# Half of the copies of turned probabilities in the media attention go to ScalarE instead of VectorE

### What is the reference?

```python
qn = layernorm(x, ln_q_g, ln_q_b)
q = qn @ Wq * scale
kv = media @ Wkv
k, v = jnp.split(kv, 2, axis=-1)
q, k, v = (split_heads(q), split_heads(k), split_heads(v))
sim = jnp.einsum('bhid,bhjd->bhij', q, k)
sim = jnp.where(media_mask[:, None, None, :], sim, neg_inf)
attn = jax.nn.softmax(sim, axis=-1)
out = jnp.einsum('bhij,bhjd->bhid', attn, v)
```

### What was edited?

In the T steps of the media attention, units 1 and 3 (the second and the fourth) are copied out of PSUM by ScalarE, in its own sequence at the place where the step stood. Units 0 and 2 stay with VectorE. Buffers, banks and the list of steps are the same.

```diff
@@ ScalarE, attention()
                 if stage == "V" and a == "media" and n == 0:
                     evacuate(w, "media.pv.0", m.o2T[:, 0:4, :].rearrange("p c t -> p (c t)"))
+                if stage == "T" and a == "media" and n % 2:
+                    b = wait_filled(act, w, f"media.pT.{n}")
+                    if n >= 2:
+                        wait_filled(act, w, "media.pv.0")
+                    nc.scalar.copy(m.pT[:, n % 2, :], b[:, :]).then_inc(gone(w, f"media.pT.{n}"), 1)
@@ VectorE, attention()
-                if stage == "T" and a == "media":
+                if stage == "T" and a == "media" and n % 2 == 0:
                     b = wait_filled(dve, w, f"media.pT.{n}")
                     if n >= 2:
                         wait_filled(dve, w, "media.pv.0")
                     nc.vector.tensor_copy(m.pT[:, n % 2, :], b[:, :]).then_inc(gone(w, f"media.pT.{n}"), 1)
```

### What does the profiler show before the change?

The page is one execution under the profiler, slowest core; times in us unless marked ns, Lnnn a source line. Parts: engine busy times, 40 slices in busy tenths (PEclk is TensorE's granted clock), DMA queues, the critical chain, the costliest instruction groups (busy, mean ns, idle before and its releaser), DMA issues.

```text
span 685.5 us, 11462 instructions
## 1 busy us (share of the span) xinstructions
PE 614.9 (90%) x4306; PEld 476.6 (70%) x4306; DVE 355.4 (52%) x885; ACT 321.5 (47%) x1041; POOL 77.5 (11%) x171
## 2 busy tenths in 40 slices
PE   3987795998899998989899999999999998999794
PEld 1664673865777676657686877878887877897572
DVE  2767846468644884664535534445335453424312
ACT  2565820467522773752245325654444475254222
POOL 2000000000010001000101201312201232100200
PEclk9998997999999999989999999999999999999586
DMA  8600000000000000120100040000000000000000
GB/s 292 222 0 1 1 1 0 2 1 0 3 1 0 1 3 0 42 98 1 63 1 1 16 170 1 9 1 1 1 9 16 1 1 1 1 9 1 1 0 23
DMA packets 12979, 17.11 MB, mean 25 GB/s; under 512 B 1432, under 2 KB 10751, under 8 KB 12799
## 3 DMA queue, kind: packets, MB, share of 16 engines
q1 hardware_dynamic: 12238, 14.67, 6.4%
q10 hardware_dynamic: 688, 1.72, 0.6%
HBM read 15.35 MB, written 1.05 MB: 24 GB/s over the span
## 4 chain that ended last, share of the span: by engine, by line
PE 76%; DVE 11%; ACT 8%; issue 3%; DMA 1%; POOL 1%; SPq 0%; POOLq 0%; ACTq 0%; DVEq 0%
PE bank L942 28%; PE bank L1104 12%; PE bank L950 12%; PE bank L933 9%; PE bank L1113 6%; PE bank L977 3%; ACT pr L526 3%; PE bank L1009 3%; DVE mx L703 2%; DVE pT L722 1%; ACT g L536 1%; PE bank L984 1%; PE bank L959 1%; ACT pT L517 1%; DMA tt_i<-in_types_T 1%
## 5 line engine op out<-in xcount | busy, mean ns | idle before, releaser
L942 PE MATMUL bank<-w_ring,g 128*128 128x256 f32 (+1 forms) x544 | 157.8, 443 | 4.9 <-ACT g L536 2.1
L942 PEld LDWEIGHTS bank<-w_ring,g 128*128 128x128 f32 x544 | 105.8, 201 | 44.1 <-issue 31.1
L526 ACT ACTIVATE pr<-bank,mx 128x128 f32<-128x128 f32 x384 | 118.3, 386 | 33.5 <-DVE mx L703 33.0
L490 ACT ACTIVATE g<-bank 128x256 f32<-128x256 f32 (+2 forms) x136 | 56.3, 430 | 138.7 <-PE bank L933 60.5
L1104 PE MATMUL bank<-g,w_ring 128*128 128x128 f32 x768 | 89.2, 276 | 1.2 <-ACT g L536 1.2
L1104 PEld LDWEIGHTS bank<-g,w_ring 128*128 128x128 f32 x768 | 87.2, 192 | 3.0 <-issue 2.3
L933 PE MATMUL bank<-cst,g 128*128 128x128 f32 (+1 forms) x280 | 52.7, 295 | 31.2 <-DVE g L758 17.2
L703 DVE TENSOR_REDUCE mx<-bank 128x4 f32<-128x512 f32 x96 | 64.2, 683 | 26.4 <-PE bank L984 15.1
L933 PE MATMUL bank<-cst,pr 128*128 128x128 f32 x384 | 59.6, 285 | 9.1 <-ACT pr L526 4.8
L933 PEld LDWEIGHTS bank<-cst,g 128*128 128x128 f32 (+1 forms) x280 | 34.5, 145 | 46.8 <-issue 29.8
L454 POOL TENSOR_SCALAR vare<-var 128x1 f32<-128x1 f32 x56 | 10.9, 195 | 483.8 <-ACT g L505 400.4
(11 more groups left out here) (123 smaller groups left out, 753.6 us busy)
## 6 DMA issues: line engine op xcount, KB each, us to landing
w_ring<-in_L_xattn_W SPq DMA_DIRECT2D x2, 1024.0 KB, 8.8
x<-in_x SPq DMA_DIRECT2D x8, 128.0 KB, 4.8
w_ring<-in_L_xattn_W_gate SPq DMA_DIRECT2D x2, 512.0 KB, 4.4
w_ring<-in_L_xattn_Wkv SPq DMA_DIRECT2D x1, 1024.0 KB, 7.0
w_ring<-in_L_xattn_Wq SPq DMA_DIRECT2D x1, 1024.0 KB, 5.0
w_ring<-in_L_xattn_Wo SPq DMA_DIRECT2D x1, 1024.0 KB, 5.5
out<-x SPq DMA_DIRECT2D x8, 128.0 KB, 1.7
w_ring<-in_L_xattn_v_qkv ACTq DMA_DIRECT2D x1, 768.0 KB, 4.5
```

The costliest lines, as they stand in the source:

```text
L490: nc.scalar.activation(to, of(b), func, **kw).then_inc(gone(w, name), 1)
L526: i = nc.scalar.activation(m.pr[:, n % 2, h * P:(h + 1) * P], b[:, h * P:(h + 1) * P], exp, bias=m.mx[:, n % 3, h:h + 1], **kw)
L942: i = mm(b[:, 0:width], stationary, moving, start=k == 0, stop=k == len(pairs) - 1)
```

### How fast was the old version?

| | before |
|---|---|
| median of 3 runs | 682.97 us (681.65 to 683.76) |
| the profiled execution's own time | 687.33 us |
| its span | 685.5 us |
| TensorE busy (matmul) | 614.9 us, 90% |
| VectorE busy | 355.4 us, 52% |
| ScalarE busy | 321.5 us, 47% |
| GpSimd busy | 77.5 us, 11% |
| TensorE on the chain that ended last | 76% |

### Did it help?

Change in run time: +1.4%.

| | before | after |
|---|---|---|
| median, same chip | 682.75 us (681.65 to 683.76, 4 runs) | 693.3 us (692.51 to 693.75, 4 runs) |
| the profiled execution's own time | 687.33 us | 692.94 us |
| its span | 685.5 us | 691.1 us |
| TensorE busy | 614.9 us | 612.3 us |
| VectorE busy | 355.4 us | 345.5 us |

The changed kernel is slower: the ratio is 1.0139, with a 95% interval of 1.0104 to 1.0173. The two medians alone are 10.6 us apart, a ratio of 1.0155; against the 684.22 us that the kernel before took in 31 later runs, the changed kernel's 693.3 us is 9.1 us more, a ratio of 1.0133. The spans of the two profiles differ by only 5.6 us, because the profiled execution of before took 4.6 us more than its median. A part of that can be seen: from 636 to about 652 us, its TensorE ran at half the clock.

A forecast was written before the change was run, and what follows sets the result against it. The prediction took TensorE to bound the kernel where the change acts. It summed 682.97 us - 0.1 (shorter copy) - 0.5 (earlier maxima) + 1.0 (order on ScalarE) = 683.4 us, with a range of 680.6 to 687.0 us.

The forecast's parts named there:

- TensorE bounds the stretch and the engines' totals are small change: From 367 to 630 us TensorE is busy 256.16 of 263 us; VectorE loses 11.0 us, ScalarE gains about 9.7 us.
- the copy is not slower on ScalarE: Each moved 128x512 copy of the probabilities: 0.60 to 0.61 us on ScalarE, against 688 ns on VectorE.
- 1 us for sixteen copies in a fixed order: In ScalarE's program order, other rows' exponentials and the moved copies delay each other; mostly slack, adding 1.0 us.
- a shorter copy at the last unit: At 647.42 us, last row, ScalarE is free and the copy is about 0.08 us shorter; counted as 0.1 us gained.
- earlier maxima: VectorE, relieved of 16 copies, makes its maxima a little earlier; counted as 0.5 us gained.
- The slack: From 367 to 630 us ScalarE idles half the time; most delays between its copies and exponentials were to fall there.
- the place of which the prediction said that a copy moved there helps little or nothing: At 566.52 us TensorE waited for three copies queued on VectorE; ScalarE is in a long burst of exponentials there.
- few waits before, so few after: TensorE waited only 2.1 us for these copies in the whole run, in two places, so little is on the path.
- The forecast for the other side: Around 550 to 575 us, without VectorE's queue, copy waits and part of 3.4 us normalisation waits vanish: 679.9 us; faster by over 0.3%: 0.20.

### Why was the prediction wrong?

**The cause.** The kernel became slower, by 10.6 us, because ScalarE's fixed sequence of steps had six of the sixteen copies at places where they make TensorE wait. The places came from steps in which ScalarE had had nothing to do. Some came behind a step that waits for a bank which TensorE fills later, some ahead of copies whose banks had long been full. With all sixteen copies still on ScalarE, but eleven of them at other places in its sequence, the kernel took 1.0018 times as long as before (0.9987 to 1.005), against 1.0139 for the change as it was made. With only the six given back to VectorE the ratio was 0.9985 (0.9954 to 1.0015).

**Right: TensorE bounds the stretch and the engines' totals are small change.** The prediction had TensorE busy for 256.16 of the 263 us from 367 to 630 us (its rows add up to 256.15, and VectorE's to 117.92 and not 117.93), and took the 11.0 us that VectorE loses and the 9.7 us that ScalarE gains for work off the path. By the two profiles VectorE lost 9.9 us of busy time (355.4 to 345.5) and ScalarE gained 7.2 us (321.5 to 328.7). With 16 useless copies of 631 ns added to ScalarE at the same places, 10.1 us in all, the kernel took 0.9985 times as long as before. The load is not the cause.

**Right: the copy is not slower on ScalarE.** It was forecast at 0.60 to 0.61 us and took 585 ns in the median, against 688 ns on VectorE. The Trainium skill ("Trainium Architecture — The Big Picture", section "The five engines, in one table") calls VectorE up to about 3 times as fast per element in simple arithmetic; for this float32 copy out of PSUM the trace has it slower, and the measurement decides.

**Wrong: 1 us for sixteen copies in a fixed order.** The sum was 682.97 us, less 0.1 us for a shorter copy at the last unit and 0.5 us for earlier maxima, and 1.0 us more for the order. The prediction named the mechanism, exponentials and copies of other rows standing behind a copy that waits in program order, and the copy behind them, and said that most of it falls into slack, 1 us in all. That step failed in its size, by a factor of seven. Compared instruction by instruction with the kernel that has the six copies back on VectorE, TensorE lost 1.22, 1.13, 1.41, 1.34, 0.80 and 1.10 us at six places, 7.0 us together.

The slack was taken from ScalarE's idle share of about half. But the idle time of an engine that walks a fixed list can't be used for a step further down the list. In the kernel before, about 288 of the 364 us in which ScalarE was idle ended when TensorE filled the bank that it was waiting for. In the changed kernel ScalarE stood idle for 2.84 us with a filled bank of probabilities waiting, since another row's transposes, which TensorE makes later, came first in its list; at the same place it had stood idle for 2.85 us before the change. So it went at three of the places, behind a bank filled later (1.15, 1.05 and 1.04 us of TensorE's waiting). At two, the copy came too early and held back banks that had been full before; with the waits alone and no copy on ScalarE these two were seen again, 1.12 and 0.78 us (1.61 and 1.27 us in the changed kernel, 0.2 us or less before). At one, the copy stood behind exponentials, 1.86 us of waiting instead of 1.07 us; this is the place of which the prediction said that a copy moved there helps little or nothing.

Of the two small gains in the sum, the first is in the trace: at the last unit TensorE's wait went from 0.99 to 0.88 us. No run shows the 0.5 us of earlier maxima; with ten copies on ScalarE at places that cost nothing, the ratio was 0.9985 (0.9954 to 1.0015).

**Wrong: few waits before, so few after.** That TensorE waited only 2.1 us for these copies when VectorE made them was taken for a measure of how little they are on the path. It says that VectorE's list had them in time. It says nothing of another engine's list. TensorE was busy for 256.15 of 263 us there, so there was no idle time of its own to hide a new wait in, and each wait of about 1 us came out in the time in full.

**Missing: the clock.** The sum had no term for it. In the changed kernel, TensorE's granted clock fell from 1.00 to 0.50 between 580 and 581 us and was back at 584 us: 32 matmuls took 5.44 us, where they took 3.81 us in the profile before, 1.63 us more. The full rate is 2.4 GHz, the lower level 1.2 GHz. In the 20 us up to these matmuls TensorE had been busy for 14.97 us, and for 17.02 us up to the same matmuls before. In four kernels TensorE waited at least half a microsecond longer around 565 us than before: the changed one, the one with ten of ScalarE's copies at other places, the one in which ScalarE only waited, and the one with a single copy on ScalarE. All four had such a fall between 565 and 586 us in their profile; the kernel before and the three others had none there. It fits all eight that the waits bring the falls on, but each of them is one execution. The Trainium skill ("TensorE: Matmul & The Clock Gate", section "Part 1: The HAM clock gate") describes a gate that sets the clock by how busy TensorE has been; these profiles agree with it.

**The forecast for the other side** (faster, since VectorE's queue delayed maxima and copies) did not come about: TensorE's waits for the copies went from 2.1 to 6.0 us, and those for GpSimd's normalisation from 3.4 to 5.0 us. The latter were also 4.9 us in the kernel with useless copies and 5.0 us in the one with six copies back, which had no loss, so that they are not part of the cause.

**What stays open.** Up to the last matmuls the comparison with the kernel that has six copies back gives 9.1 us of loss (they begin at 685.33 and 674.87 us, 10.46 us apart, less 1.37 us before the first wait), of which 7.0 us are the waits, 1.63 us the clock, and about 0.5 us not assigned. The medians differ by 10.6 us, or 9.1 us against the later runs of the kernel before. What is left can't be assigned: the kernel before alone ranged from 681.65 to 690.36 us, with a mean granted clock from 0.968 down to 0.952.

### What carries over to other kernels?

Before moving a step to another engine, write down what stands just before and just behind it in that engine's fixed order, and compare each with the order in which the producer fills the buffers: a step behind one that is filled later, or ahead of one that was filled earlier, is a possible new wait, whatever the engine's idle share. Where the producer is the bound and is busy for 97% of the time, such a wait cost its full length here. If the order can be changed, change it together with the engine, and test the load by itself with a useless copy: here that separated the two in one run.

### What was not expected of the hardware?

A wait in a dense stretch can be followed by a loss greater than its length. With ten copies moved to other places in ScalarE's sequence, TensorE was busy for only 0.66 of 3 us at 563 us and then ran for 6 us at a granted clock of 0.50; through this it fell back by 3.0 us more (4.87 us behind the kernel with six copies back on VectorE at the next product, and 1.83 us at this one). With one copy alone on ScalarE, a wait of 1.72 us, 0.65 us longer than before, was followed by two falls, at 565 and at 575 us, through which it fell back by 3.3 us more. Nor is a fall always tied to the change: the kernel before had one in its profiled execution from about 636 us, and its runs ranged from 681.67 to 689.57 us on one chip, so that a difference of a few microseconds needs many runs or the trace.

ScalarE's copy of 128x512 float32 values from SBUF (128 columns of constants, read four times) took 631 ns in the mean, and the one out of PSUM 593 ns, so that the source in SBUF is no cheaper here.
